# Set-up of an experts stage: normalisation of the rows ahead of the weight split, and the split shared by three engines

**Profiler page.** One profiled execution on the slowest core, in us unless ns is written; L12 is line 12 of the kernel. 1 busy time (PEld: TensorE's weight loads), 2 busy tenths in 40 slices (PEclk: granted clock), 3 DMA queues, 4 the chain that ended last, 5 costly groups with the idle time before them and its releaser, 6 DMA issues. The chain is left out here.

```text
span 5761.0 us, 97974 instructions
## 1 busy us (share of the span) xinstructions
PE 4760.1 (83%) x27689; PEld 2815.3 (49%) x27689; DVE 4565.5 (79%) x8035; ACT 3985.3 (69%) x5494; POOL 2866.8 (50%) x3215
## 2 busy tenths in 40 slices
PE   4788888888888888888888888888888769996999
PEld 2444444444444444444444444444444445554666
DVE  4788888888888888888888888888888656666664
ACT  2777787777877777787778778777777634443332
POOL 5555555555555555555555555555555334443233
PEclk9899999999999999999999999999999879998999
DMA  1000000000000000000000000000000000000000
GB/s 22 11 8 8 8 8 8 8 8 8 8 8 9 8 10 8 8 8 8 8 8 8 8 8 8 8 9 10 8 8 8 3 9 1 2 2 15 3 5 8
DMA packets 34197, 45.35 MB, mean 8 GB/s; under 512 B 24521, under 2 KB 24585, under 8 KB 34058
## 3 DMA queue, kind: packets, MB, share of 16 engines
q1 hardware_dynamic: 32010, 43.49, 2.8%
q0 software_dynamic: 2048, 0.14, 0.1%
HBM read 39.40 MB, written 4.19 MB: 8 GB/s over the span
## 5 line engine op out<-in xcount | busy, mean ns | idle before, releaser
L608 PE MATMUL banks<-ident,att 128*128 128x128 f32 x8192 | 1220.4, 300 | 533.4 <-DVE ag L543 339.2
L608 PEld LDWEIGHTS banks<-ident,att 128*128 128x128 f32 x8192 | 1027.9, 155 | 1094.0 <-DVE ag L543 539.6
L429 POOL TENSOR_SCALAR near<-mag 128x512 int32<-128x512 f32 x1024 | 779.2, 761 | 1257.0 <-ACT mag L502 1135.3
L650 PE MATMUL banks<-kT,qT 128*128 128x512 f32 x2048 | 1131.4, 642 | 60.3 <-DVE mx L570 59.0
L423 POOL TENSOR_SCALAR mag<-mag 128x512 f32<-128x512 f32 x1024 | 880.3, 864 | 567.9 <-DVE mag L561 532.5
L667 PE MATMUL outp<-work,vo 128*64 128x512 f32 x2048 | 960.6, 602 | 0.0
L667 PE MATMUL outp<-sinb,vo 128*64 128x512 f32 x2048 | 960.6, 602 | 0.0
L561 DVE SCALAR_TENSOR_TENSOR mag<-near,mag 128x512 f32<-128x512 int32 x1024 | 798.1, 784 | 110.1 <-POOL near L429 109.9
L478 ACT ACTIVATE work<-banks,halfpi 128x1024 f32<-128x1024 f32 x512 | 570.5, 1115 | 413.6 <-PE banks L608 311.5
L418 POOL TENSOR_SCALAR att<-att,rs 128x1024 f32<-128x1024 f32 x512 | 734.3, 1434 | 226.6 <-DVE rs L537 184.7
L520 DVE TENSOR_TENSOR work<-banks,work 128x1024 f32<-128x1024 f32 x512 | 624.7, 1220 | 158.2 <-ACT work L478 153.5
(11 more groups left out here) (197 smaller groups left out, 6387.9 us busy)
## 6 DMA issues: line engine op xcount, KB each, us to landing
x<-xT_dram SPq DMA_DIRECT2D x128, 256.0 KB, 3.5
xT_dram<-xT SPq DMA_DIRECT2D x8, 256.0 KB, 3.0
out<-hres SPq DMA_DIRECT2D x8, 256.0 KB, 2.6
base<-in_L_tok_turns,idx POOLq DMA_INDIRECT x64, 2.4
wqk<-in_L_attn_Wq SPq DMA_DIRECT2D x64, 16.0 KB
wqk<-in_L_attn_Wk SPq DMA_DIRECT2D x64, 16.0 KB
wqk<-in_L_attn_bq SPq DMA_DIRECT2D x64, 0.2 KB
wqk<-in_L_attn_bk SPq DMA_DIRECT2D x64, 0.2 KB
```

Source lines behind the costliest of these rows:

```text
L429: nc.gpsimd.tensor_scalar(near[:, n % 4], mag[:, n % 4], 1.0 / 6.0, 1.0, ALU.add, ALU.mult).then_inc(rounded, 1)
L608: mm = nc.tensor.matmul(turn_pair(k)[:, c, i * P:(i + 1) * P], att[:, p, 4 * half + i, kt * P:(kt + 1) * P], ident[:], is_transpose=True, ...
L650: nc.tensor.matmul(score_bank(n), qT[:, p, (n // 2) * P:(n // 2 + 1) * P], kT[:, p, (n % 2) * 512:(n % 2 + 1) * 512], start=True, stop=Tru ...
```

**Timings so far.**

| | us |
|---|---|
| time, median of 3 runs | 5767.98 |
| lowest and highest | 5761.31, 5770.59 |
| the profiled execution's own time | 5762.87 |
| its span in the trace | 5761.0 |
| TensorE matmul busy in it | 4760.1 (83%) |
| VectorE busy | 4565.5 (79%) |
| ScalarE busy | 3985.3 (69%) |
| GpSimd busy | 2866.8 (50%) |

**Reference program.**

```python
flat  = rmsnorm(x, ln2_w).reshape(-1, 64)            # 8 * 1024 rows of 64
probs = softmax(flat @ router_w.T)                   # 8 experts
tp, ti = top_k(probs, 2);  tp = tp / (sum(tp) + 1e-9)
weights = sum(tp[..., None] * one_hot(ti, 8), axis=1)
for e in range(8):                                   # HID = 170
    hh  = silu(flat @ w1[e].T) * (flat @ w3[e].T)
    out = out + weights[:, e:e+1] * (hh @ w2[e].T)
return x + out
```

**Patch.** On VectorE, the reduction of the squares, the inverse root and the scaling of the first batch now come first. The wait for the loads and the scaling and splitting of the weights follow. Of the split VectorE keeps the scaling, the first cast and the subtractions; ScalarE makes the second cast of each weight and the third, lower-half, cast (after it has copied out the transposed rows of the first batch); GpSimd copies the first piece to the upper half of the third. TensorE no longer waits for the split before the transposes, but before the first unit; the first logits wait for the scaled router alone.

```diff
@@ gpsimd
             nc.gpsimd.iota(rank_i[:], pattern=[[0, TB], [-1, NE]], base=NE, channel_multiplier=0).then_inc(ranked, 1)
+            for i in range(2):
+                pool.wait_ge(wsplit, 2 * i + 1)
+                nc.gpsimd.tensor_copy(wp[up, i, 2], wp[up, i, 0]).then_inc(wcopy, 1)
@@ scalar
             tokens_out(0, 0)
+            for i, w in enumerate((w1, w3)):
+                act.wait_ge(wsplit, 2 * i + 2)
+                nc.scalar.activation(wp[:, i, 1], w[:], ACT.Copy).then_inc(wcast, 1)
+            for i, w in enumerate((w1, w3)):
+                act.wait_ge(wsplit, 5 + i)
+                nc.scalar.activation(wp[low, i, 2], w[low], ACT.Copy).then_inc(wcast, 1)
             exponentials(0)
@@ vector
-            dve.wait_ge(w_in, 128)
-            nc.vector.tensor_scalar(rt[:], rt[:], lnw[0:D, 0:1], None, ALU.mult).then_inc(wmul, 1)
-            for t in (w1, w3):
-                nc.vector.tensor_scalar(t[:], t[:], lnw[:, 0:1], None, ALU.mult).then_inc(wmul, 1)
-            dve.wait_ge(wmul, 3)
-            up, low = slice(0, D), slice(D, P)
-            for i, w in enumerate((w1, w3)):
-
-                nc.vector.tensor_copy(wp[:, i, 0], w[:]).then_inc(wsplit, 1)
-                dve.wait_ge(wsplit, 6 * i + 1)
-                nc.vector.tensor_tensor(w[:], w[:], wp[:, i, 0], ALU.subtract).then_inc(wsplit, 1)
-                dve.wait_ge(wsplit, 6 * i + 2)
-                nc.vector.tensor_copy(wp[:, i, 1], w[:]).then_inc(wsplit, 1)
-                dve.wait_ge(wsplit, 6 * i + 3)
-                nc.vector.tensor_tensor(w[:], w[:], wp[:, i, 1], ALU.subtract).then_inc(wsplit, 1)
-                dve.wait_ge(wsplit, 6 * i + 4)
-                nc.vector.tensor_copy(wp[low, i, 2], w[low]).then_inc(wsplit, 1)
-                nc.vector.tensor_copy(wp[up, i, 2], wp[up, i, 0]).then_inc(wsplit, 1)
-            dve.wait_ge(ranked, 1)
-            nc.vector.tensor_copy(rank[:], rank_i[:]).then_inc(wmul, 1)
             dve.wait_ge(sqd, 1)
             nc.vector.tensor_reduce(s2[:], sq[:], AX, ALU.add).then_inc(rm, 1)
...
             dve.wait_ge(rm, 3)
-            dve.wait_ge(wmul, 4)
...
             scale_tokens(0)
+            dve.wait_ge(w_in, 128)
+            nc.vector.tensor_scalar(rt[:], rt[:], lnw[0:D, 0:1], None, ALU.mult).then_inc(wmul, 1)
+            for i, w in enumerate((w1, w3)):
+                nc.vector.tensor_scalar(w[:], w[:], lnw[:, 0:1], None, ALU.mult).then_inc(wmul, 1)
+                dve.wait_ge(wmul, i + 2)
+                nc.vector.tensor_copy(wp[:, i, 0], w[:]).then_inc(wsplit, 1)
+                dve.wait_ge(wsplit, 2 * i + 1)
+                nc.vector.tensor_tensor(w[:], w[:], wp[:, i, 0], ALU.subtract).then_inc(wsplit, 1)
+            for i, w in enumerate((w1, w3)):
+                dve.wait_ge(wcast, i + 1)
+                nc.vector.tensor_tensor(w[:], w[:], wp[:, i, 1], ALU.subtract).then_inc(wsplit, 1)
+            dve.wait_ge(ranked, 1)
+            nc.vector.tensor_copy(rank[:], rank_i[:]).then_inc(wmul, 1)
+            dve.wait_ge(wmul, 4)
             split_tokens(0, 0)
@@ tensor
-            pe.wait_ge(wmul, 3)
-            pe.wait_ge(wsplit, 12)
...
             piece(0, 0, "x")
+            pe.wait_ge(wmul, 1)
             piece(0, 0, "l")
+            pe.wait_ge(wsplit, 6)
+            pe.wait_ge(wcast, 4)
+            pe.wait_ge(wcopy, 2)
```

More of the change, by code:

```diff
@@ L1168, in experts @@
         names = ("w_in ranked wmul rm sqd rooted scaled xTd xT_sb logit routed lexp hpd silud hhd opd woutd folded added "
-                 "out_dma wsplit xsplit").split()
+                 "out_dma wsplit wcast wcopy xsplit").split()
         (w_in, ranked, wmul, rm, sqd, rooted, scaled, xTd, xT_sb, logit, routed, lexp, hpd, silud, hhd, opd, woutd, folded,
-         added, out_dma, wsplit, xsplit) = (ctx.enter_context(nc.semaphore("e_" + n)) for n in names)
+         added, out_dma, wsplit, wcast, wcopy, xsplit) = (ctx.enter_context(nc.semaphore("e_" + n)) for n in names)
         NU = 2 * NC
@@ L1211, in over_batches @@
             body(B, B % 2)
+        up, low = slice(0, D), slice(D, P)
         block = ctx.enter_context(nc.Block())
```

**Effect.** About level: a run takes 0.21% less time than it did.

| | before | after |
|---|---|---|
| time, median of 22 runs each, us | 5768.61 | 5755.19 |
| lowest to highest | 5755.32 to 5779.25 | 5746.63 to 5764.08 |
| ratio after / before | | 0.9979, 95% interval 0.9973 to 0.9986 |
| span of the profiled execution | 5761.0 | 5760.5 |

What follows compares the result with a forecast made beforehand. It took one serial chain on VectorE, between causal attention and the first expert unit, as the bound. Set-up 14.5 us shorter, less 0.5 for clock and GpSimd contention: 5768.0 - 14.0 = 5754.0 us, range 5749 to 5761.

Steps and rivals of the forecast that it cites:

- the reduction hides under the loads: Before the first expert unit: reduction starts when the squares are ready, 5299.0, leaving VectorE free by about 5306, when weights land.
- The copy-out of the rows off VectorE's path: Set-up: ScalarE copies the transposed rows from about 5308.1 to 5309.1, 9.1 us after the reduction starts.
- ScalarE's casts of 128x1408: Weight split: each takes about 1.4 us, scaled from 1.02 for 1024 columns, fitting between VectorE's steps with little waiting.
- The length of the weight chain: VectorE's scaling and splitting of weights: 15.1 us loses 4.6 us of casts and copies, lasting about 10.6, to 5317.1.
- this danger: Weight split: GpSimd's copies may slow VectorE's steps; 0.5 us taken off, together with a later clock rise.
- a later rise of TensorE's clock: First units: a longer gap after the transposes may delay the rise a little; shares the 0.5 us taken off.
- the batches behind the set-up run as before: After the set-up: later batches run the same instructions and should move rigidly, with no change in length.
- the strongest case against: Eight batches: changed streams cost each 3 us more waiting between engines, outweighing the set-up, 5778 us; slower given 0.03.

**Why the prediction was nearly right, and where 2 us went.**

**The main cause of the measured gain is the order of work on VectorE.** Three lengths are used here, each from one trace per kernel. The set-up runs from the start of ScalarE's Square, which makes the squares of all rows, to the end of VectorE's split of the first rows; the weight chain is VectorE's scaling and splitting of the weights within it; the rest is what follows the set-up. Before, VectorE sat idle for 12.87 us until the weights had landed, split them, and only then came the 10.1 us from the reduction of the squares to the end of the copy-out of the transposed rows. The squares had been ready since 5299.0, and nothing in that work needs a weight. With the order alone changed, and the whole split still on VectorE, the set-up fell from 41.55 to 31.59 us and the kernel's time by 0.16% (interval 0.02 to 0.30%). The sharing of the split alone took 2.56 us off the set-up, 38.99 instead of 41.55, and gave a ratio of 0.9991 (0.9979 to 1.0003), which can't be told from no change. Both together: 28.83 us, 12.72 less, and 0.21% of the time measured (0.14 to 0.27%). The three intervals of the times overlap, so it is the set-ups, 9.96 us against 2.56, that show the order as the main cause.

**That the reduction hides under the loads**, as the prediction said, was right. In the changed kernel the reduction started 0.03 us after the squares, the rows were scaled before the loads were in, and VectorE waited 0.58 us for them instead of 12.87. The prediction had the scaling end at about 5306 and the loads at 5306.5, counted as in the execution before; that half microsecond is the one measured.

**The copy-out of the rows off VectorE's path** was right: predicted 9.1 us after the start of the reduction, measured 9.0, in parallel with the weight chain. ScalarE's casts of 128x1408, estimated at 1.4 us from one of 1024 columns, took 1.38, and VectorE didn't wait for them.

**The length of the weight chain was the term that was mis-sized.** The prediction took the 4.6 us of removed instructions off VectorE's 15.1 us and wrote 10.6 (it is 10.5); the chain measured 12.55. What it priced too low is that GpSimd's two copies hold VectorE up. A scaling of 128x1408 took 2.04 us where its twin took 0.94, a subtraction 2.78 where its twin took 1.61: 2.27 us in all. With the copies taken off GpSimd and made by VectorE itself, both steps were back to 0.94 and 1.6 us with ScalarE's casts still running beside them, the chain was 11.15 us although VectorE had two more copies to make, and the set-up was 27.37 us, 1.46 shorter than in the changed kernel. With each GpSimd copy made twice, two more steps grew by 1.0 and 1.2 us and the chain to 14.75; one of the two, a cast, had no ScalarE instruction beside it. The prediction named this danger but gave it only a share of half a microsecond. Handing the copies to GpSimd removed two copies of 0.52 us from VectorE and cost it 2.27: ScalarE's four casts alone took the chain from 15.2 to 11.15 us, and GpSimd's copies brought it back up to 12.55.

The Trainium skill states the rule behind it, in "SBUF — State Buffer", section "Who interferes with whom": VectorE and GpSimd share a pair of ports under an exclusive lock, taken by casts, copies and `tensor_scalar` in their two-port modes, and by instructions with two SBUF inputs against a GpSimd instruction that reads SBUF; whoever comes first keeps it for the whole instruction and the other is blocked. The traces agree where they can show it; whether the scaling and the cast ran in a two-port mode they don't show. The GpSimd copy that came 0.04 us after a VectorE subtraction left that at its normal 1.63 us and was itself recorded with 2.81 us; the VectorE step behind was the one that paid, by 1.1 us; and the statement of the Trainium skill in the same section that ScalarE never waits for anyone fits ScalarE's casts, 1.38 us with or without GpSimd's copies beside them.

**The clock.** The prediction feared a later rise of TensorE's clock, since the pause between the first logits and the units gets longer (12 us instead of 1.6). The rise came no later. Windows of the kernel before and then of the changed one, the first unit having started at 5337.1 in one and 5337.3 in the other (columns: stretch, length, busy time of PE, PEld, DVE, ACT and POOL, granted clock, DMA share, GB/s):

```profile
5341.00:5345.00 4.00, 4.00 (x16) 1.54 (x15) 3.73 (x13) 1.20 (x2) 0.00 (x0) 0.78 0.00 0
```

```profile
5337.00:5341.00 4.00, 3.28 (x8) 1.35 (x10) 3.16 (x15) 2.14 (x3) 0.00 (x0) 0.50 0.00 0
5341.00:5345.00 4.00, 3.56 (x16) 1.38 (x15) 3.69 (x14) 1.19 (x2) 0.00 (x0) 0.93 0.01 2
```

Both run at half clock (1.2 GHz) until 5341, the kernel before with a granted clock of 0.50 from 5337 as well, and are at full clock (2.4 GHz) by 5345; the higher mean of the changed one, 0.93 against 0.78, means that its rise came about 1 us earlier. That isn't a gain to count on. Worked out from the granted clock of stretches of 1 us, the rise came 2.7 to 5.7 us after the first unit's start in the six traces, latest in the kernel before, where the pause is shortest, and 5.3 us after it with the order alone changed, where the pause is longest (14.5 us). So these traces show no delay by a longer pause, and single executions of nearly the same stage differ by up to 3 us.

**That the batches behind the set-up run as before** fits: from the end of the set-up to the end of the span 424.1 us before and 423.4 after. In the six traces this length lies between 422.9 and 427.8 us, so a change of some microseconds there couldn't be seen. But the strongest case against, three more microseconds of waiting in each of eight batches, would have made it 448, and is excluded.

**The sum.** Predicted: 14.5 us less set-up, 0.5 off for contention and clock, 14.0 us gained and 5754.0 us. Measured: 12.7 us less set-up, a ratio of 0.9979 (8 to 16 us), and 5755.2 us. The gap of 1.8 us in the set-up is the 2.27 us of GpSimd's copies less about 0.5: the prediction allowed 10.8 us for the chain and its waits (10.6 and a few tenths), and without the 2.27 it measured 10.3. That the predicted time came within 1.2 us of the measured median is in part luck, as the interval of the gain is 8 us wide. As the gain lies so near to 0.2% (11.5 us), even 22 runs of each kernel leave open on which side of it the change stands.

**What to carry to other kernels.**

Look for the wait with the largest idle time in a set-up, here 12.87 us for the loads, and ask what of the later chain needs none of that data: moving this ahead gave four fifths of what the set-up lost (9.96 of 12.72 us), without any work leaving the engine. When work is handed from VectorE to GpSimd, don't count only what leaves VectorE: a GpSimd copy of 1408 bfloat16 columns freed 0.52 us and cost 1.1, while the same kind of work given to ScalarE cost VectorE nothing. For a change of 12 us in a kernel whose unchanged first 5300 us vary by 30 us between executions, compare the stage from its own first instruction.

**What was not expected of the hardware.**

- Six executions started the experts stage between 5277.82 and 5308.26 us, with the same program ahead of it. This spread is over twice the gain.
- The profile counts blocked time as busy. The GpSimd copy is recorded with 2.81 us, of which about 1.6 lie under the VectorE subtraction that was there first, and only 1.1 to 1.2 held VectorE up; the blocked VectorE scaling is recorded with 2.04 us, with no idle time and no releaser. Neither the list of waits nor the chain names the contention: it shows only when two instances of one line and shape differ, and in the chain once as a longer step (1.97 us) and once as "issue" (1.14 us).
